# Batch 0's causal mask as a TensorE product, a new order of steps, and waits moved to the consumer, in an eight-core two-layer transformer kernel

## The edit

Two functions for the exponential's mask, the list of steps, and the places of the waits:

1. For batch 0 (`MASKED_BY_PRODUCT`) 12 products of the mask matrix with the identity are put into PSUM ahead of the scores of `exp`, POOL's 12 `affine_select` are left out, and `mix` waits for ACT's last exponential of its half. Batches 1 to 3 stay as they were.
2. `ORDER` is rewritten. The same 335 steps are in it.
3. The chains of DVE and POOL get `mark` (raise the semaphore) and `settle` (wait for it); several waits stand now ahead of the instruction that needs the result.

```diff
+MASKED_BY_PRODUCT = (0,)
+MASKED_BY_POOL = [b for b in range(B) if b not in MASKED_BY_PRODUCT]
...
 w1 spin65
-a0 stats
-w1 spin50
 p0 ident
-a0 sig
-w1 spin19
+a0 stats sig
+w1 spin50 spin19 spin89 spin44
 a0 keys ctx
 p0 small
-a0 proj_kv logistic0 logistic1 logistic2 query
-k0 kv_mat kv_re kv_im
-a0 dft proj_q
+a0 proj_kv logistic0 logistic1 logistic2 query dft
+k0 kv_mat kv_re
+a0 proj_q nyquist
 p0 sums
+k0 kv_im
 f0 q_mat
-a0 nyquist
+a1 stats keys
 f0 ham0 ham1
-p0 wsum
-f0 ham2 ham3 spectrum inverse
-p0 round0 round1 clip0 clip1 ternary0
-a1 stats keys
-f0 x1 centre
+p0 wsum round0 round1
+f0 ham2 ham3
+a1 ctx
+f0 spectrum
+p0 clip0 clip1
+a1 sig
+p0 ternary0
+f0 inverse x1 centre
 p0 ternary1
-w1 spin89
 f0 int1
-a1 ctx
+a1 proj_kv logistic0
 f0 int1_T
-a1 sig
-w1 spin44 spin64
-f0 ffn1_0 gelu0
-a1 proj_kv logistic0
-f0 amax0 ffn1_1 gelu1
-a1 logistic1 logistic2
+w1 spin64
+a1 logistic1
+f0 ffn1_0 gelu0 amax0
+a1 logistic2
+f0 ffn1_1 gelu1
 k1 kv_mat
 f0 amax1 int2_cols int2
 a1 query
-k1 kv_re kv_im
-f0 int2_T ffn2
+f0 int2_T
+k1 kv_re
+f0 ffn2
+b0 qstats
 a1 dft
-b0 qstats qpad
+b0 qpad
 a1 proj_q
-f1 q_mat ham0
-b0 query_T0 query_T1
+b0 query_T0
+k1 kv_im
+b0 query_T1
 w1 spin16
-b0 max0 max1 max2
+b0 max0 max1 max2 max3
+f1 q_mat
+w1 spin59 spin66
+b0 shift0
+w1 spin55
+b0 max4 exp0 max5 exp1
+f1 ham0
+b0 exp2 shift1
 f1 ham1
 a1 nyquist
-w1 spin59
-b0 max3 shift0 max4 exp0 max5 exp1 exp2
-w1 spin66
-b0 shift1
-w1 spin55 spin12
-b0 exp3 mix0 exp4 exp5
-f1 ham2 ham3 spectrum inverse
+f1 ham2
+b0 exp3
+f1 ham3
+b0 mix0 exp4
+f1 spectrum
+b0 exp5
+f1 inverse
+a2 keys
+f1 x1 centre
 b0 mix1
-w1 spin2 spin42
-f1 x1
-w1 spin31
-f1 centre
-a2 keys
 f1 int1
...
 f2 int1_T
+w1 spin2
+b1 exp5
+f2 ffn1_0
+w1 spin42
+a3 keys
 b1 mix1
...
-e3 up0 up1 rank down0 gates up2 down1 ...
+e3 up0 up1 down0 rank gates up2 down1 ...
+w1 spin31 spin4
 """
...
+                    elif it in MASKED_BY_PRODUCT:
+                        heads = 2 if wide else 4
+                        mm(Bb.bank(it, (kind, n))[:, :].rearrange("p (h c) -> p h c", h=heads)[:, :, 0:128], mask_sb[:],
+                           ident16_sb[:].unsqueeze(1).broadcast_to([P, heads, P]), start=True, stop=False, skip_group_check=True)
...
-                                     start=kind == "exp", stop=True, skip_group_check=True)
+                                     start=kind == "exp" and it not in MASKED_BY_PRODUCT, stop=True, skip_group_check=True)
...
-                pe.wait_ge(s_masked, 12 * it + 6 * (half + 1))
+                if it in MASKED_BY_PRODUCT:
+                    Bb.wait_drained(pe, it, ("exp", ROUNDS[3 * half + 2][1]))
+                else:
+                    pe.wait_ge(s_masked, 12 * MASKED_BY_POOL.index(it) + 6 * (half + 1))
...
-                        act.wait_ge(s_sums, n + 1)
+                        if n == 0:
+                            act.wait_ge(s_sums, 1)
...
-                def __call__(self, ins):
+                def mark(self, ins):
                     self.k += 1
                     ins.then_inc(self.s, 1)
+                def settle(self):
                     pool.wait_ge(self.s, self.base + self.k)
+                def __call__(self, ins):
+                    self.mark(ins)
+                    self.settle()
...
                 if name.startswith("exp"):
+                    if it in MASKED_BY_PRODUCT:
+                        return
```

More of the change, by code:

```diff
@@ L114 @@
 a1 query
-k1 kv_re kv_im
-f0 int2_T ffn2
+f0 int2_T
+k1 kv_re
+f0 ffn2
+b0 qstats
 a1 dft
-b0 qstats qpad
+b0 qpad
 a1 proj_q
-f1 q_mat ham0
-b0 query_T0 query_T1
+b0 query_T0
+k1 kv_im
+b0 query_T1
 w1 spin16
-b0 max0 max1 max2
+b0 max0 max1 max2 max3
[6 more added lines that the diff above has]
+b0 exp2 shift1
 f1 ham1
 a1 nyquist
-w1 spin59
-b0 max3 shift0 max4 exp0 max5 exp1 exp2
-w1 spin66
-b0 shift1
-w1 spin55 spin12
-b0 exp3 mix0 exp4 exp5
-f1 ham2 ham3 spectrum inverse
-b0 mix1
-w1 spin2 spin42
-f1 x1
-w1 spin31
-f1 centre
-a2 keys
+f1 ham2
[7 more added lines that the diff above has]
+f1 x1 centre
+b0 mix1
 f1 int1
+a2 ctx
 b0 heads
-a2 ctx
-f1 int1_T ffn1_0 gelu0
-w1 spin4
-b0 y
+f1 int1_T ffn1_0
+b0 y
+w1 spin12
+f1 gelu0
 a2 proj_kv
@@ L147 @@
 b0 moe
+k2 kv_mat
+f1 gelu1 amax1
 a2 query
-k2 kv_mat kv_re
-f1 gelu1 amax1
-e0 up0 up1
 b0 logits
-f1 int2_cols int2
+f1 int2_cols
+e0 up0
+k2 kv_re
+e0 up1
 a2 dft
+f1 int2
+k2 kv_im
 e0 rank down0
[L156 to L159, removed]
+f1 int2_T ffn2
 a2 proj_q
 b1 qstats
+e0 up2 gates
+b1 qpad
 f2 q_mat
 e0 down1 up3
-b1 qpad
-e0 down2 up4
+f2 ham0
 a2 nyquist
-f2 ham0 ham1
 b1 query_T0
+e0 down2
+b1 query_T1 max0 max1 max2
+e0 up4
+f2 ham1
+b1 max3
+f2 ham2
 e0 down3
[L170 to L173, removed]
+b1 shift0
+f2 ham3
+e0 up5
+b1 max4 exp0
 f2 spectrum
-e0 up6
[L176 to L180, removed]
+b1 max5
+e0 down4
+b1 exp1
+f2 inverse
+b1 exp2
+f2 x1
+b1 shift1
+f2 centre
+e0 up6
+b1 exp3 mix0
 f2 int1
-e0 down5 up7
+b1 exp4
+e0 down5
 f2 int1_T
-b1 mix0 exp4 exp5
-f2 ffn1_0 gelu0
-e0 down6 up8
+w1 spin2
[3 more added lines that the diff above has]
+a3 keys
 b1 mix1
[L188 to L191, removed]
+f2 gelu0 amax0 ffn1_1
 a3 ctx
 f2 gelu1
-e0 down8
+b1 heads
+e0 up7
 f2 amax1
 a3 proj_kv
-b1 y moe
+b1 y
+a3 query
 f2 int2_cols int2
+e0 down6
 k3 kv_mat kv_re
+e0 up8
+a3 dft
 f2 int2_T
-e1 up0 up1
-k3 kv_im
+e0 down7
+b1 moe
 f2 ffn2
 b1 logits
-a3 query
 b2 qstats
@@ L208 @@
 b2 qpad
-e1 down0 gates up2 down1
-a3 dft
-b2 query_T0 query_T1 max0 max1 max2
+k3 kv_im
 a3 proj_q
-b2 max3 shift0
-a3 nyquist
+e0 down8
+e1 up0 up1
+b2 query_T0
+e1 down0
+b2 query_T1 max0 max1
+a3 nyquist
+b2 max2
+e1 gates
+b2 max3
+e1 up2
+b2 shift0
+f3 q_mat
+b2 max4
+e1 down1
+b2 exp0
 e1 up3
-f3 q_mat ham0 ham1
-b2 max4 exp0 max5 exp1 exp2
+f3 ham0
+b2 max5 exp1 exp2
 e1 down2
-f3 ham2 ham3
+f3 ham1
 b2 shift1
+f3 ham2
 e1 up4
-b2 exp3 mix0 exp4 exp5
-f3 spectrum inverse x1 centre int1
-e1 down3 up5 down4
-f3 int1_T
[L226 to L230, removed]
-b2 y
-e1 down6 up8
-f3 amax1 int2_cols
+b2 exp3
+f3 ham3
+b2 mix0
+f3 spectrum
+b2 exp4
+e1 down3
+b2 exp5
+f3 inverse x1
+b2 mix1
+f3 centre int1
+e1 up5 down4
+b2 heads
+f3 int1_T
+e1 up6
+f3 ffn1_0
+b2 y
+f3 gelu0
+e1 down5 up7
+f3 amax0 ffn1_1
+e1 down6
+f3 gelu1 amax1
+e1 up8
+f3 int2_cols int2
 b2 moe
-f3 int2
 e1 down7 down8
@@ L239 @@
 f3 ffn2
[L240 to L245, removed]
+b3 qstats
+e2 rank up0
+b3 qpad
+e2 up1 down0 up2 gates
+b3 query_T0
+e2 down1
+b3 query_T1 max0 max1 max2
+e2 up3
+b3 max3
 e2 down2
-b3 shift0
+b3 shift0 max4
 e2 up4
-b3 max4 exp0 max5 exp1 exp2
+b3 exp0 max5
 e2 down3
-b3 shift1
+b3 exp1 exp2 shift1
 e2 up5 down4
@@ L577, in key_value_step @@
                 A.wait_drained(eng, it, ("proj_kv", 1))
-                link(quaternion_matrices(eng, mat_kv, raw_kv))
+                quaternion_matrices(eng, mat_kv, raw_kv).then_inc(steps, 1)
                 return
@@ L581, in key_value_step @@
             link.k = 1 if part == 0 else 4
+            eng.wait_ge(steps, 6 * it + link.k)
             products(eng, prod_kv[:, 0], key[:, 0], value[:, part])
@@ L591, in key_value_step @@
             last = eng.tensor_tensor(o[:, 2], k1[:, 2], k0[:, 3], ALU.subtract)
[L592 to L595, removed]
+            last.then_inc(steps if part == 0 else s_kv, 1)
         block = stack.enter_context(nc.Block())
@@ L1247, in prepare_small @@
                 v.tensor_copy(mask_sb[:], mask_in)
-                step(v.tensor_scalar(bias_sb[:], bias_sb[:], float(S), None, ALU.mult), 1)
+                v.tensor_scalar(bias_sb[:], bias_sb[:], float(S), None, ALU.mult).then_inc(s_prep_steps, 1)
             def step(ins, n):
@@ L1382, in stage_a @@
                     A.wait_full(dve, it, ("proj_kv", 0))
+                    if first(it):
+                        dve.wait_ge(s_prep_steps, 1)
                     v.tensor_tensor(raw_kv[:, 0].rearrange("p v c n -> p (v c n)"), A.bank(it, ("proj_kv", 0))[:, :],
@@ L1395, in stage_f @@
                     quaternion_matrices(v, mat_q, raw_q).then_inc(s_matrices, 1)
-                    dve.wait_ge(s_matrices, it + 1)
-                    dve.wait_ge(s_kv, it + 1)
                 elif name.startswith("ham"):
+                    if name == "ham0":
+                        dve.wait_ge(s_matrices, it + 1)
+                        dve.wait_ge(s_kv, it + 1)
                     hamilton(int(name[3]))
```

35 lines of the change are left out of this document (25 added, 10 removed).

## What the kernel has to compute

```python
x = x + tanh(g_xattn[0]) * L0_xattn(layernorm(x), ctx)   # spectral attention
x = x + tanh(g_ffn[0])   * L0_ffn(layernorm(x))          # ternary weights, int8 activations
x = x + tanh(g_xattn[1]) * L1_xattn(layernorm(x), ctx)   # causal attention, 16 heads of 16
x = x + tanh(g_ffn[1])   * L1_ffn(layernorm(x))          # 8 experts, top 2, and a shared one
# L0_xattn: 10 steps of s = 3.9*s*(1-s) from a sigmoid of each row's norm scale the queries;
#   Q, K, V projections (K, V of the context), FFT over the sequence, two Hamilton (quaternion)
#   products with a filter, inverse FFT
# L0_ffn: rmsnorm, rows quantised to int8, weights to -1/0/1, gelu, the same again
# L1_xattn:
scores = einsum('bhqd,bhkd->bhqk', q, k) / sqrt(16)
scores = where(tril, scores, finfo.min); attn = softmax(scores); out = attn @ v
# L1_ffn: hidden = relu(x @ w1[e].T)**2, out = hidden @ w2[e].T, weighted by the gates
```

## The kernel as it stood

| | us |
|---|---|
| runs (3) | 328.48, 342.27, 350.87; median 342.27 |
| span of the profiled execution, slowest core (core 5) | 337.6 |
| spans of its other cores | 322.2 to 337.5 |
| PE busy on core 5 | 293.3 (87%) |
| DVE, ACT, POOL busy on core 5 | 216.4 (64%), 184.2 (55%), 85.5 (25%) |

### Its profile

How to read it: one execution, slowest core, us unless ns; L and a number is a source line. 1 busy time by engine, 2 the same in 40 slices (tenths; PEclk the granted TensorE clock), 3 DMA queues, 4 the chain that set the end, 5 groups by cost and what they waited for, 6 DMA issues and landing times.

```text
span 337.6 us, 5229 instructions; the slowest of 8 cores (322.2 to 337.6 us)
## 1 busy us (share of the span) xinstructions
PE 293.3 (87%) x1840; PEld 214.6 (64%) x1840; DVE 216.4 (64%) x575; ACT 184.2 (55%) x278; POOL 85.5 (25%) x260
## 2 busy tenths in 40 slices
PE   0970885678989999999898899989999999999995
PEld 0540452653445688866666586667789767888884
DVE  1289757869656878585645997975785782274222
ACT  2337486534837782526594685464776747524331
POOL 5705737114621101123220201354011003210000
PEclk9985577588888888888889999999999999999999
DMA  6999840000020000000003000000000000000000
GB/s 172 288 319 342 204 60 0 0 1 3 2 24 7 0 2 1 3 0 2 0 2 31 31 3 1 2 0 2 0 0 34 2 0 2 0 2 32 2 0 31
DMA packets 22475, 13.55 MB, mean 40 GB/s; under 512 B 17777, under 2 KB 21297, under 8 KB 21938
## 3 DMA queue, kind: packets, MB, share of 16 engines
q1 hardware_dynamic: 22450, 13.23, 14.8%
HBM read 12.18 MB, written 1.05 MB: 39 GB/s over the span
## 4 chain that ended last, share of the span: by engine, by line
PE 69%; DVE 9%; POOL 8%; ACT 6%; issue 4%; DMA 1%; SPq 1%; POOLq 0%; DVEq 0%; ACTq 0%
PE ps L921 18%; PE ps L930 18%; PE ps L729 4%; DVE q_pad L1485 3%; PE ps L761 3%; PE ps L752 3%; PE ps L711 3%; PE ps L817 3%; PE ps L856 3%; PE ps L863 2%; PE ps L796 2%; PE ps L786 2%; PE ps L821 2%; PE ps L844 2%; POOL st_a L531 1%
## 5 line engine op out<-in xcount | busy, mean ns | idle before, releaser
L921 PE MATMUL ps<-y_t,moe_sb 128*128 128x256 f32 x288 | 71.7, 396 | 0.7 <-issue 0.7
L930 PE MATMUL ps<-moe_sb,relu_sb 128*128 128x256 f32 x288 | 71.2, 393 | 0.0
L921 PEld LDWEIGHTS ps<-y_t,moe_sb 128*128 128x128 f32 x288 | 55.9, 198 | 9.1 <-issue 1.2
L930 PEld LDWEIGHTS ps<-moe_sb,relu_sb 128*128 128x128 f32 x288 | 55.6, 197 | 9.1 <-issue 1.1
L1560 DVE SCALAR_TENSOR_TENSOR x_all<-ps,gate,x_all 128x256 f32<-128x256 f32 x64 | 28.0, 479 | 33.9 <-PE ps L930 33.7
L1096 ACT ACTIVATE relu_sb<-ps 128x512 f32<-128x512 f32 x36 | 21.5, 596 | 45.1 <-PE ps L921 45.1
L1217 POOL TENSOR_SCALAR_AFFINE_SELECT probs<-probs 128x256 f32<-128x256 f32 (+1 forms) x48 | 23.6, 506 | 45.5 <-ACT probs L962 43.8
L1485 DVE TENSOR_REDUCE q_pad<-ps 128x2 f16<-128x512 f32 (+1 forms) x48 | 29.8, 690 | 3.4 <-PE ps L711 3.3
L962 ACT ACTIVATE probs<-ps 128x512 f32<-128x512 f32 x48 | 24.8, 607 | 1.8 <-PE ps L711 1.8
L962 ACT ACTIVATE q_t<-ps 128x1024 f16<-128x1024 f16 x16 | 16.1, 1026 | 15.4 <-PE ps L752 15.4
L1098 ACT ACTIVATE relu_sb<-relu_sb 128x512 f32<-128x512 f32 x36 | 22.7, 632 | 1.1
(11 more groups left out here) (186 smaller groups left out, 505.9 us busy)
## 6 DMA issues: line engine op xcount, KB each, us to landing
moe_sb<-in_moe_t SPq DMA_DIRECT2D x2, 2304.0 KB, 17.4
probs<-in_w_t SPq DMA_DIRECT2D x2, 1024.0 KB, 9.8
x_all<-in_x SPq DMA_DIRECT2D x4, 256.0 KB, 12.5
ctx_all<-in_ctx_in SPq DMA_DIRECT2D x4, 256.0 KB, 6.2
v_all<-in_ctx_in SPq DMA_DIRECT2D x8, 128.0 KB, 5.0
out_x<-x_all SPq DMA_DIRECT2D x4, 256.0 KB, 2.2
wkv_sb<-in_wkv_t SPq DMA_DIRECT2D x1, 512.0 KB
b_sb<-in_b SPq DMA_DIRECT2D x1, 512.0 KB, 8.0
```

The lines of the kernel that those rows point to most:

```text
L921: last = mm(up_ps[:, m * S:(m + 1) * S], moe1_sb[:, c, at + m * 128:at + (m + 1) * 128], y_t[:, c, u % BUFS, :], start=c == 0, stop=c == 1)
L930: last = mm(down_ps[:, t * 256:(t + 1) * 256], relu_sb[:, g % HIDDEN_BUFFERS, m, t * 128:(t + 1) * 128], moe2_sb[:, m, at:at + 256], start ...
```

## Forecast, written ahead of the run

PE's work at its clock plus its idle time was the bound, early on a DVE, ACT and POOL chain. +1.4 - 2.6 + 1.0 - 1.5 - 0.3 + 1.0 = -1.0 us on the 342.27 median gave 341 us, range 324 to 350.

## Timing with the edit

Faster: a run takes 1.5% less time than it did.

The changed kernel takes 0.9845 of the time of the kernel before, with a 95% interval of 0.9822 to 0.9869: 323.1 us (median) beside 328.5 us for the fastest run of the kernel before, and on the median of the prediction's table (342.27 us) 337.0 us. I had forecast 341, no change that can be told at 2%. The sign and the class were right, the size was not: -5.3 us where the sum gave -1.0.

What follows compares the result with a forecast made beforehand.

Steps and rivals of the forecast that it cites:

- Start, +0.9: Ahead of `a0 keys`: 10 spin matmuls instead of 6 cost 0 to +1.8 us, part returned by the clock; taken +0.9.
- Spectrum +4.2, then -2.8 from POOL and `ffn1`: Batch 0: spectrum 4.2 us later, start included; then `centre`, `ffn1` and logistic steps give -2.8, so `int2_T` 1.4 later.
- The clock ahead of `inverse`: Batch 0: `a1 keys` and `a1 ctx` might restore the clock, shrinking `inverse`'s 6.3 us by 2.8; taken as nothing.
- Batch 0's attention, -2.6: Stage up to the first expert product: masks, DVE relief, `a2 keys` moved, `logits` earlier; -2.6 us, between -6 and +3.
- The mask's part (-0.8): Batch 0's attention: POOL's masks gone -0.3, DVE's Hamilton stretch relieved -1.0, mask products on PE +0.5 us.
- Spins, +1.0: Batch 2's feed-forward: `spin2` and `spin42` stand where nothing hides them, costing +1.0 us.
- The middle, -1.5: Where PE is the bound: finer mixing cuts into 6.9 us of idle time; between -6.9 and +4 us, taken -1.5.
- Waits, -0.3: Moved waits on DVE and POOL free an engine for a semaphore round; between 0 and -1.5 us, taken -0.3.
- Rival 1: Mixing removes the middle's whole 6.9 us of idle time and the clock is up ahead of `inverse`: 333 us, chance 0.18.
- Banks, +1.0: Fills go round on 7 PSUM banks instead of 8, stalling PE on drains: 0 to 11.1 us, taken +1.0.
- Rival 2: Seven banks bound the row maxima of batches 1 to 3, PE stalling in each of 18 rounds: 351 us, chance 0.16.

Runs made afterwards that it cites:

- x12: x10 with the first lines of the list as before (6 spin matmuls, `ident` between the statistics and `sig`): 316.6 us mean span, kernel before 324.4.
- x10: Changed kernel with 24 more spin matmuls ahead of batch 0's `int2_T`, in PE's idle stretch: 318.7 us mean span, changed kernel 319.7.
- x7: Changed kernel with `a1 ctx` moved behind batch 0's `inverse` instead of ahead of its spectrum: ratio 1.0022 to before, 325.8 us mean span.
- x1: Kernel before with only batch 0's mask products, none of the rest of the change: 324.8 us mean span, kernel before 324.4.
- x5: Changed kernel without `spin2`, `spin42`, `spin31` and `spin4`, so bank 7 joins the ring: ratio 0.9877 to before, 320.9 us mean span.
- x6: Changed kernel without `spin2` and `spin42`, last two spins kept, so 7 banks throughout: ratio 0.9895 to before, 321.2 us mean span.
- x3: Kernel before with only the new `ORDER`, mask on GpSimd and waits unmoved: 321.3 us mean span, kernel before 324.4.
- x2: Changed kernel with batch 0's mask given back to GpSimd, the rest as changed: 320.25 us mean span, changed kernel 319.7.
- x9: Changed kernel with the old list up to batch 0's first expert product, the rest in new order: ratio 0.9897 to before, 321.6 us mean span.
- x8: Changed kernel with the new list up to batch 0's first expert product, then old order, without the four late spins: 323.2 us mean span.

## Afterwards

### Why the prediction was right in its class and wrong in its size

- *Start, +0.9.* Too small. It looked right at `inverse` (39.38 on core 6), but that was luck in the choice of the core; giving the old first lines back (x12 against x10) brings `inverse` 2.9 us and the end 2.1 us forward. I counted the spins and not `ident`, which the same lines put ahead of batch 0's statistics on DVE: they begin 3.5 us later for it.
- *Spectrum +4.2, then -2.8 from POOL and `ffn1`.* Right in mechanism (39.4 and 58.2 on core 6); on the mean of the cores `inverse` came 5.7 us later. The clock ahead of `inverse`, which I had left out of the sum and kept as a bound (-2.8), came, on all eight cores; x7 shows that it is `a1 ctx` ahead of `inverse` that brings it. The two -2.8 together took back the 5.7: `int2_T` began at 62.0 us (mean of eight cores), 61.9 before (six cores), where I had forecast 64 without the clock.
- *Batch 0's attention, -2.6.* The mask's part (-0.8) was between +0.4 and -0.6 in the runs, and with the -0.6 went a clock that stayed up at 86 to 92 us, of which the sum had nothing. The products cost PE 1.0 us in the old order (x1) and not 0.5. The relief of DVE is there, 1.4 us, and lands in a wait of DVE for PE: the place that I gave as "PE is nearly free" was right, the conclusion that the path passes through DVE's stretch was not. I had also read the six row maxima of 3.69 us as beside masks; only their last 1.35 us were, though six without any mask took 3.68 us just before. The stage as a whole didn't come earlier: the first expert product began 0.8 us later, with `logits` ahead of it.
- *Spins, +1.0.* Wrong in sign: taking them out costs 1.2 to 1.5 us on the mean of the cores (x5, x6, which ran on another chip), and 0.9 from the first expert product on in x6's profile. They stand in front of a wait for `a3 keys`, cost nothing there, and keep the clock up across it.
- *The middle, -1.5.* This is the term that was mis-sized. The idle time there fell by 4.9 us on core 6 (6.9 to 2.0, of which `spin2` and `spin42` fill some 0.8 without use), and the fall of the clock behind one of its waits, 1.7 us on 4 of 6 cores, is gone besides. From the first expert product to the end the changed kernel takes 5.6 us less on the mean; some 0.8 of that are the moved waits (209.7 to 210.0 us in x3, 209.0 to 209.1 in x2). The two halves of the list, each against the waits alone (x9: -2.3, x8: -0.3), put it there too. Rival 1's mechanism is the one that happened, in the main; its total wasn't reached since the start and the attention gave nothing.
- *Waits, -0.3.* Mis-sized: -0.9 and -1.0, within my bounds.
- *Banks, +1.0.* Nothing that can be told from zero: 0.3 with an error of 0.35. Rival 2 is refuted for this order: among PE's waits after 110 us on core 6 the longest is 1.43 us for `k_pad`, and none is for a row maximum.

### What to carry to other kernels

Once the busiest engine is near full, look through its remaining waits one by one and ask of each what follows it at the lower clock: behind a wait of 1.6 us that cost as much again. Work without any use, put into such a wait, can pay for itself, and taking it away can make a kernel slower (here 1.5 us on each core where the clock then fell, for four matmuls), so its price isn't its duration. An improvement that is real in an engine's own timeline (DVE's 1.4 us) counts only if that engine isn't waiting right behind it. And a step moved to the front of a list is more than its own time: ask what it waits for, since all behind it on its engine waits too.
